# A fused attention and mixture-of-experts layer on one core: router positions, row fields and scattered stores moved to later steps of each batch

## The chip, the cores and the metric

The kernel runs on one core of one Trainium2 chip. The metric is the device time of one execution in microseconds (us). The kernel before takes 829.91 us (median of 3 runs, 829.55 to 831.52).

## The reference

The input x has 4 batches of 1024 tokens of 256 numbers, all in float32. The layer computes, in this order:

```
c_q = x @ W_DQ;  Q = [c_q @ W_UQ, rope(c_q @ W_QR)]            # 16 heads of 16 + 8
c_kv = x @ W_DKV; K = [c_kv @ W_UK, rope(x @ W_KR) for all heads]; V = c_kv @ W_UV
w = softmax(where(causal, clip(Q K^T, -80, 80), -inf) / sqrt(24))
x1 = layernorm(x + (w V) @ W_O)
probs = softmax(x1 @ Wg); the two best of 8 experts for each token, with their probabilities
out = layernorm(x1 + sum over the two experts of p * (relu(x1 W1[e] + b1[e]) W2[e] + b2[e]))
```

An expert is computed only for the tokens that chose it. So each token's row of x1 has to be sorted by expert before the experts run: the attention part counts, for every token and choice, its place in the expert's region of a scratch buffer, and stores the row there.

## The kernel before, in words

Each engine has its own instruction stream, written out in full; semaphores tie them together.

**Attention.** A batch (function `body` of each engine) is a list of 96 steps, called u below, in four groups of 24 (one group is four heads). A step is one key tile of 128 keys, two heads, and 512 queries. Steps 0 to 7 of a group work on the first 512 queries and steps 8 to 23 on the second; steps 0 to 7 and 16 to 23 of a group touch the causal diagonal. For each step ScalarE takes the exponential (L835), VectorE clips it (L1127), and on diagonal steps GpSimd masks it (`mask`, L1349). TensorE works in pairs of steps: at an even u it issues the scores of u and u+1 (L699), then the products with V (`pv`, L719) of the pair six steps earlier (LAG is 6), and then one smaller job. `pv` waits for the clip of both steps, or on diagonal steps for the mask of both. The exponential of step u needs the buffer of step u-8, so it waits for that pair's `pv`.

**Smaller jobs.** Beside the pairs run, at steps given by the tables `PLAN` and `PROJ_AT`: the projections of the next group's heads (`proj`, matmul L633, two VectorE evacuations L992 and L995, in steps 5 and 7 of each group, so at u = 53 and 55 in the third group), the transposes of the finished heads (`ot`, L638), and for the batch after, the transposes of x (`x_t`), the latent (`c_t`, L607, at u = 56 and 58) and the shared rope key (`kr`, L614 and L982, at u = 60 and 61).

**The router of the batch before.** While batch b runs, VectorE finishes the router of batch b-1 (only for b = 1, 2, 3; `late` in the code): `largest` and `experts_of` at u = 44 and 45, `gates_of` at 47, and from `POS_AT` on, which is 50: `loads_before` for half of the tiles at 50 and the other half at 51 (L1088), `positions` at 52 (L1093 to L1098), `send_off` at 53 (L1103 to L1114), which writes the four row fields beside each row of x1 and the destinations `pos`. In each step of VectorE's stream the order is: evacuations, router work, clip.

**The scattered stores.** GpSimd stores the rows of x1 of batch b-1 in 16 indirect DMAs (`scatter`, L1368), one for each tile and choice, at the steps of `SCATTER_AT`. The first waits for `pos`. In a step, the scatter stands ahead of the mask.

**The planner.** In the last batch VectorE also works out which expert each tile of 128 sorted rows belongs to (`plan_stage`, ten stages, one every third step from `PLAN_AT`, which is 56).

**The experts.** After the last pair of attention come 71 tiles, with the last batch's router woven into the first of them (`TAIL`). SyncE loads each tile's rows (`load_rows`, L489) and its up weights (L497). Ahead of the first load it waits for the planner's tables and for all 48 scattered stores of the batches 0 to 2. TensorE transposes the rows (L772), multiplies (L784, L795), and GpSimd adds the weighted rows to x1 by indirect DMA (L1401). SyncE also waits for the scattered stores in the batches 2 and 3, before it loads rows of x for the residual and the next batch.

Of the kernel before, what the change touches and what calls it, by code (L numbers as in the profile page):

```python
# [78 lines left out]
def is_diag(u):  # L79
    _, c, kt, _ = UNITS[u]  # L80
    return kt >= 4 * c
# [15 lines left out]
PROJ_AT = [4, 6]  # L97


RSTD_AT, NORM_AT, ROUTE_AT, EXP_AT, GATES_AT, POS_AT = 20, 22, 44, 46, 47, 50  # L100
PLAN_AT, PLAN_EVERY, PLAN_STAGES = 56, 3, 10
LAST_JOBS = {3 * PER_G + 16: ("at", 0), 3 * PER_G + 18: ("at", 1)}
SCATTER_AT = list(range(56, 64)) + list(range(80, 88))


def misc_jobs():
# [80 lines left out]
def tiles_of(h):  # L187

    return range(TILES) if h is None else range(h * TILES // 2, (h + 1) * TILES // 2)
# [7 lines left out]
def part(b, h, per_batch=1):  # L197

    if h is None:
        return (b + 1) * per_batch  # L200

    return b * per_batch + (h + 1) * max(per_batch // 2, 1)
# [23 lines left out]
def layer(nc, x, w_dq, w_uq, w_qr, w_dkv, w_uk, w_uv, w_kr, w_o, wg, w1, b1, w2, b2,  # L226
          c_ident, c_sel, c_rope, c_rope_q, c_tri, c_iota, out, dbg=None):
    ctx = ExitStack()
    with ctx:
# [201 lines left out]
        with nc.Block() as block:  # L431
# [907 lines left out]
            def _(pool):  # L1339
                chain = Tally()  # L1340

                def mask(b, u):

                    _, c, kt, _ = UNITS[u]
                    o = offset_in_chunk(c, kt)
                    pool.wait_ge(s_clip, b * NU + u + 1)
                    pool.nop(nofuse=True)
                    pp = p_sb[:, u % P_SLOTS, :, o:o + P]
                    nc.gpsimd.affine_select(out=pp, in_=pp, compare_op=ALU.is_ge, fill=0.0, base=0,  # L1349
                                            pattern=[[0, 2], [1, P]], channel_multiplier=-1).then_inc(s_mask, 1)  # L1350

                def rstd_of(b, h=None):

                    ts = span(h)
                    pool.wait_ge(s_stat, part(b, h, TILES))
                    pool.nop(nofuse=True)
                    nc.gpsimd.tensor_scalar(rstd[:, ts], mv[:, ts, 1:2], EPS, None, ALU.add).then_inc(c_pool, 1)
                    pool.wait_ge(c_pool, chain.next())
                    nc.gpsimd.tensor_tensor(rstd[:, ts], rstd[:, ts], expo[:, ts], ALU.pow).then_inc(s_rstd, 1)

                def scatter(b, n, h=None):

                    k, t = n % 2, n // 2
                    if t == tiles_of(h)[0] and k == 0:
                        pool.wait_ge(s_posr, part(b, h))
                        pool.wait_ge(s_x1, part(b, h, TILES))
                        pool.nop(nofuse=True)
                    nc.gpsimd.indirect_dma_start(  # L1368
                        out=xs_d, out_offset=bass.IndirectOffsetOnAxis(ap=pos[:, k, t:t + 1], axis=0),
                        in_=z[:, b % 2, t, :], in_offset=None).then_inc(s_scat, 16)  # L1370

                def body(b, late):
                    for u in range(NU):
                        if late and u == RSTD_AT:
                            rstd_of(b - 1)
                        if late and u in SCATTER_AT:
                            scatter(b - 1, SCATTER_AT.index(u))
                        if is_diag(u):
                            mask(b, u)

# [6 lines left out]
                for b in range(B):  # L1387
                    body(b, b > 0)
# [108 lines left out]
```

## Time and profile before

| | |
|---|---|
| the profiled execution | 829.1 us, of which the span from first to last instruction is 827.4 us |
| median of 3 runs | 829.91 us |
| TensorE (matmul) busy | 750.9 us, 91% of the span |
| VectorE busy | 477.8 us, 58% |
| ScalarE busy | 465.5 us, 56% |
| GpSimd busy | 320.5 us, 39% |
| chain that ended last | TensorE 74%, VectorE 9%, ScalarE 6%, issue 4%, GpSimd 3%, DMA 2% |
| mean granted TensorE clock | 0.981 |

The busy times are sums over the span; a share below 100% does not tell whether the engine held anyone up. The chain is followed back from the last instruction, at each step to whatever released it. Batch 0 runs from about 20 us, a batch takes some 125.5 us, and the experts start at about 511 us.

### The profile page before, as it was taken

Reading aid. Unit: us, or ns where it says so; the run is one execution under the profiler, and the core shown is the slowest. Engines: PE = TensorE matmul, PEld = TensorE weight load, DVE = VectorE, ACT = ScalarE, POOL = GpSimd, SP = SyncE. Lnnn points to the kernel's source line nnn. Section 1 sums busy time; section 2 is a strip of 40 time slices with the busy share of each in tenths; the row PEclk is TensorE's granted clock in tenths of the full one; section 3 lists DMA queues with packets and bytes.
Section 4 is the critical chain, followed back from the end, with each engine's and each line's share of the span. In section 5 each row is a group of like instructions: output and inputs, shape, how many; then the busy total and the mean of one; then the engine's idle time right before and its main releaser. Section 6 shows DMA issues by size and latency. Waiting matters only on the chain.

```text
span 827.4 us, 19775 instructions
## 1 busy us (share of the span) xinstructions
PE 750.9 (91%) x5787; PEld 432.6 (52%) x5788; DVE 477.8 (58%) x1466; ACT 465.5 (56%) x882; POOL 320.5 (39%) x445
## 2 busy tenths in 40 slices
PE   6898999999999999999999789999999999999930
PEld 3322333433333433333433224888999999999920
DVE  2565566687666787665687886356543333332334
ACT  2768667568658558668557674333434343434308
POOL 2132122042546041546141574235655443344435
PEclk9999999999999999999999999999999999999975
DMA  6002800010103010103010115477999888888758
GB/s 164 1 2 73 285 2 1 1 53 26 52 8 122 1 53 27 44 10 103 1 42 12 46 40 181 122 210 179 263 274 259 216 216 206 216 206 214 163 135 300
DMA packets 74253, 93.69 MB, mean 113 GB/s; under 512 B 9696, under 2 KB 53568, under 8 KB 74048
## 3 DMA queue, kind: packets, MB, share of 16 engines
q1 hardware_dynamic: 59488, 73.77, 28.6%
q0 software_dynamic: 13296, 17.83, 11.7%
q10 hardware_dynamic: 1392, 1.12, 0.5%
q8 instruction: 40, 0.66, 0.3%
q14 instruction: 37, 0.30, 0.1%
HBM read 65.30 MB, written 27.41 MB: 112 GB/s over the span
## 4 chain that ended last, share of the span: by engine, by line
PE 74%; DVE 9%; ACT 6%; issue 4%; POOL 3%; DMA 2%; SPq 1%; DVEq 0%; ACTq 0%; POOLq 0%
PE scores L699 16%; PE scores L784 14%; PE scores L795 14%; PE acc L719 11%; ACT p_sb L835 5%; PE misc L650 3%; PE scores L633 3%; DVE p_sb L1127 2%; PE misc L627 2%; PE scores L772 2%; PE misc L638 2%; PE misc L607 1%; DVE fst L1332 1%; POOL expert_in_scratch L1368 1%; PE misc L621 1%
## 5 line engine op out<-in xcount | busy, mean ns | idle before, releaser
L835 ACT ACTIVATE p_sb<-scores 128x1024 f32<-128x1024 f32 (+3 forms) x384 | 295.3, 816 | 143.8 <-PE scores L699 143.7
L1127 DVE TENSOR_SCALAR p_sb<-p_sb 128x1024 f32<-128x1024 f32 (+3 forms) x384 | 227.0, 604 | 109.0 <-ACT p_sb L835 105.6
L1349 POOL TENSOR_SCALAR_AFFINE_SELECT p_sb<-p_sb 128x256 f32<-128x256 f32 x256 | 111.8, 449 | 312.9 <-DVE p_sb L1127 312.9
L699 PE MATMUL scores<-heads 32*128 32x512 f32 (+3 forms) x1536 | 178.1, 532 | 22.3 <-ACT p_sb L835 19.4
L1401 POOL DMA_INDIRECT x_scratch<-x_in,dest x71 | 110.3, 1553 | 149.6 <-DMA x_scratch<-x_in,dest 68.7
L936 ACT ACTIVATE x_t<-scores,b_t 128x128 f32<-128x128 f32 x284 | 81.0, 368 | 147.8 <-PE scores L784 132.2
L719 PE MATMUL acc<-p_sb,v_aug 128*17 128x512 f32 (+3 forms) x1536 | 161.0, 491 | 0.0
L784 PE MATMUL scores<-x_t,w_sb 128*128 128x128 f32 x1136 | 138.6, 275 | 0.4 <-ACT x_t L927 0.4
L795 PE MATMUL scores<-w_sb,x_t 128*128 x568 | 134.5, 380 | 0.2 <-ACT x_t L936 0.2
L784 PEld LDWEIGHTS scores<-x_t,w_sb 128*128 128x128 f32 x1136 | 132.5, 192 | 0.7 <-ACT x_t L927 0.6
L1280 DVE TENSOR_TENSOR x_t<-scores,b_sb 128x256 f32<-128x256 f32 x71 | 30.2, 425 | 152.5 <-PE scores L795 119.1
L699 PEld LDWEIGHTS scores<-heads 32*128 32x128 f32 x1536 | 62.0, 183 | 102.1 <-ACT p_sb L835 67.8
L795 PEld LDWEIGHTS scores<-w_sb,x_t 128*128 128x128 f32 x568 | 102.5, 190 | 11.7 <-issue 0.6
L719 PEld LDWEIGHTS acc<-p_sb,v_aug 128*17 128x17 f32 x1536 | 25.6, 95 | 104.4 <-issue 65.5
L1368 POOL DMA_INDIRECT expert_in_scratch<-z,pos x64 | 71.5, 1117 | 19.2 <-issue 18.3
L633 PE MATMUL scores<-latent,wup 64*128 64x512 f32 x128 | 36.1, 641 | 4.9 <-DVE heads L995 4.9
L927 ACT COPY x_t<-scores 128x256 f32<-128x256 f32 x71 | 26.5, 374 | 9.9 <-PE scores L772 6.7
L650 PE MATMUL misc<-wo,attn_t 128*128 128x256 f32 x120 | 29.8, 391 | 0.3 <-DVE z L1014 0.3
L650 PEld LDWEIGHTS misc<-wo,attn_t 128*128 128x128 f32 x120 | 21.6, 189 | 13.1 <-issue 5.5
L992 DVE TENSOR_TENSOR heads<-scores,rope 128x512 f32<-128x512 f32 x32 | 22.0, 688 | 9.0 <-PE scores L633 7.7
L1287 DVE TENSOR_SCALAR x_in<-x_t,row_gate 128x256 f32<-128x256 f32 x71 | 26.4, 372 | 0.3
L638 PEld LDWEIGHTS misc<-ident,o_t 128*128 128x128 f32 x128 | 13.5, 140 | 25.1 <-issue 17.7
(168 smaller groups left out, 549.6 us busy)
## 6 DMA issues: line engine op xcount, KB each, us to landing
w_sb<-in_L_ffn_W_dram SPq DMA_DIRECT2D x79, 512.0 KB, 7.5
kr<-expert_in_scratch SPq DMA_DIRECT2D x36, 130.0 KB
latent<-expert_in_scratch SPq DMA_DIRECT2D x35, 130.0 KB
x_scratch<-z SPq DMA_DIRECT2D x4, 1024.0 KB, 4.5
p_sb<-x_scratch SPq DMA_DIRECT2D x8, 512.0 KB, 7.7
out_dram<-p_sb SPq DMA_DIRECT2D x8, 512.0 KB, 3.2
x_in<-in_L_attn_x_dram SPq DMA_DIRECT2D x12, 256.0 KB, 3.4
z<-in_L_attn_x_dram SPq DMA_DIRECT2D x3, 1024.0 KB, 5.4
```

What stands on the lines that cost most here:

```text
L633: mm = nc.tensor.matmul(bank, wup[rows, g].rearrange("p j d -> p (j d)"), latent[rows, c * CHUNK:(c + 1) * CHUNK], start=True, stop=True)
L650: mm = nc.tensor.matmul(misc[:, t * D:(t + 1) * D], attn_t[:, n % 2, dt, t * P:(t + 1) * P], wo[:, dt, :], start=dt == 0, stop=dt == DT - 1)
L699: mm = nc.tensor.matmul(scores[:, SCORES_AT[b, u + j // 2] % S_SLOTS, j % 2, o:CHUNK], heads[rows, g % 2, 1, kt * P:(kt + 1) * P], heads[r ...
L719: mm = nc.tensor.matmul(acc[QUAD * j:QUAD * j + DH + 1, o:CHUNK], v_aug[:, b % 2, kt, 4 * g + j, :], p_sb[:, (u + j // 2) % P_SLOTS, j % 2 ...
L784: mm = nc.tensor.matmul(ps_h[slot][:, f * P:(f + 1) * P], w1_sb[:, held, dt, f * P:(f + 1) * P], xs_t[:, slot, dt, :], start=dt == 0, stop ...
L795: mm = nc.tensor.matmul(ps_y[slot][:, 0:D], h_t[:, slot, f, :], w2_sb[:, e, f, :], start=f == 0, stop=f == FT - 1)
L835: nc.scalar.activation(p_sb[:, u % P_SLOTS, :, o:CHUNK], scores[:, SCORES_AT[b, u] % S_SLOTS, :, o:CHUNK], ACT.Exp, scale=SCALE).then_inc( ...
L936: out = nc.scalar.activation(h_t[:, slot, f, :], ps_h[slot][:, f * P:(f + 1) * P], ACT.Relu, bias=b1_t[:, bass.ds(e * FT + f, 1)])
L1127: nc.vector.tensor_scalar(pp, pp, EXP_LO, EXP_HI, ALU.max, ALU.min).then_inc(s_clip, 1)
L1349: nc.gpsimd.affine_select(out=pp, in_=pp, compare_op=ALU.is_ge, fill=0.0, base=0, pattern=[[0, 2], [1, P]], channel_multiplier=-1).then_in ...
L1368: nc.gpsimd.indirect_dma_start(out=xs_d, out_offset=bass.IndirectOffsetOnAxis(ap=pos[:, k, t:t + 1], axis=0), in_=z[:, b % 2, t, :], in_of ...
L1401: nc.gpsimd.indirect_dma_start(out=x1_d, out_offset=bass.IndirectOffsetOnAxis(ap=dest[:, held], axis=0), in_=y[:, held, :], in_offset=None ...
```

## The change

The router work of `loads_before`, `positions` and `send_off` moves seven steps later, from 50 to 53 to 57 to 60. The planner starts at 61 in place of 56, so its last stage is at 88 and no longer at 83. The 16 scattered stores were one a step at 56 to 63 and at 80 to 87; now two are at 62 and 63, and fourteen at 80 to 86, two a step.

```
-RSTD_AT, NORM_AT, ROUTE_AT, EXP_AT, GATES_AT, POS_AT = 20, 22, 44, 46, 47, 50
-PLAN_AT, PLAN_EVERY, PLAN_STAGES = 56, 3, 10
+RSTD_AT, NORM_AT, ROUTE_AT, EXP_AT, GATES_AT, POS_AT = 20, 22, 44, 46, 47, 57
+PLAN_AT, PLAN_EVERY, PLAN_STAGES = 61, 3, 10
-SCATTER_AT = list(range(56, 64)) + list(range(80, 88))
+SCATTER_AT = [62, 63] + [u for u in range(80, 88) for _ in range(2)][:14]
                     for u in range(NU):
                         if late and u == RSTD_AT:
                             rstd_of(b - 1)
-                        if late and u in SCATTER_AT:
-                            scatter(b - 1, SCATTER_AT.index(u))
+                        for m, at in enumerate(SCATTER_AT):
+                            if late and u == at:
+                                scatter(b - 1, m)
                         if is_diag(u):
                             mask(b, u)
```

## Rows read from the trace of the kernel before

**Rows 1.** Busy time by stretch: stretch, length, busy (instructions) of PE, PEld, DVE, ACT, POOL

```profile
120.00:220.00 100.00, 96.38 (x775) 37.02 (x773) 72.21 (x188) 68.69 (x100) 26.86 (x54) 1.00 0.06 20
```

**Rows 2.** Waits: who waited for whom, total us, times, longest

```profile
PE scores L633 <- DVE heads L995: 4.9, 3, 1.8
```

**Rows 3.** Timeline, batch 1, steps 51 to 58: start, length, instruction, idle before

```profile
205.14 0.85 DVE L1088 TENSOR_TENSOR load<-load,rk 128x8 f32<-128x8 f32 x4
...
206.50 0.22 DVE L1093 TENSOR_TENSOR where_<-rk,load 128x64 f32<-128x64 f32 x1
...
209.80 0.16 DVE L1103 TENSOR_SCALAR token<-token 128x8 f32<-128x8 f32 x1
209.94 1.13 PE L633 MATMUL scores<-latent,wup 64*128 64x512 f32 x4 [1.56 <-DVE heads L995]
...
210.98 0.17 DVE L1114 COPY load<-load 128x8 f32<-128x8 f32 x1
...
213.69 1.98 PE L607 MATMUL misc<-x_t,wdown 128*128 128x512 f32 x4 [0.19 <-DVE attn L1004]
```

**Rows 4.** Timeline, batch 1, steps 59 to 64

```profile
218.78 0.69 DVE L1127 TENSOR_SCALAR p_sb<-p_sb 128x1024 f32<-128x1024 f32 x1 [0.22 <-ACT p_sb L835]
...
222.02 0.42 DVE L982 TENSOR_TENSOR kr_part<-misc,rope_q 128x256 f32<-128x256 f32 x1
...
223.57 0.66 PE L638 MATMUL misc<-ident,o_t 128*128 128x128 f32 x4
...
227.25 0.41 POOL L1349 TENSOR_SCALAR_AFFINE_SELECT p_sb<-p_sb 128x256 f32<-128x256 f32 x1 [0.64 <-DVE p_sb L1127]
```

**Rows 5.** Timeline, batch 1, steps 80 to 95: first and last of 8 scatters, mask, pv(88)

```profile
245.55 1.53 POOL L1368 DMA_INDIRECT expert_in_scratch<-z,pos  x1 [0.28 <-issue]
...
255.58 1.34 POOL L1368 DMA_INDIRECT expert_in_scratch<-z,pos  x1 [0.30 <-issue]
...
256.94 0.41 POOL L1349 TENSOR_SCALAR_AFFINE_SELECT p_sb<-p_sb 128x256 f32<-128x256 f32 x1
...
260.98 1.05 PE L719 MATMUL acc<-p_sb,v_aug 128*17 128x512 f32 x8
```

**Rows 6.** All 64 scatters by source line: shortest/median/longest ns, first and last start

```profile
L1368 POOL DMA_INDIRECT expert_in_scratch<-z,pos x64: 956/1016/1623, 215.0 to 634.3; - x64
```

**Rows 7.** Timeline, batch 3 from step 80 and the first expert tiles

```profile
489.65 1.12 POOL L1368 DMA_INDIRECT expert_in_scratch<-z,pos  x1 [0.24 <-issue]
...
500.07 1.02 POOL L1368 DMA_INDIRECT expert_in_scratch<-z,pos  x1 [0.30 <-issue]
...
503.63 0.38 SPq L489 DMA_DIRECT2D kr<-expert_in_scratch  x1
...
504.43 1.70 PE L719 MATMUL acc<-p_sb,v_aug 128*17 128x512 f32 x16
...
516.07 0.44 PE L772 MATMUL scores<-ident,latent 128*128 128x128 f32 x2 [1.38 <-DMA latent<-expert_in_scratch]
```

**Rows 8.** VectorE in batch 3, steps 56 to 67: length, busy (instructions), clock, DMA

```profile
462.60:477.30 14.70, 13.20 (x36) 1.00 0.20 72
```

**Rows 9.** TensorE's last matmuls (timeline), then busy by stretch; granted clock third from last

```profile
790.46 1.99 PE L795 MATMUL scores<-w_sb,x_t 128*128 x8 [0.22 <-ACT x_t L936]
...
796.00:797.00 1.00, 0.00 (x0) 0.00 (x0) 0.00 (x0) 0.00 (x0) 0.39 (x1) 0.64 0.16 7
```

**Rows 10.** Groups by form: names, shapes, count, busy us, mean ns, idle before

```profile
L607 PE MATMUL misc<-x_t,wdown 128*128 128x512 f32 x24 | 11.9, 618 | 0.4 <-DVE attn L1004 0.4
...
L602 PE MATMUL misc<-ident,x_in 128*128 128x128 f32 x48 | 7.9, 286 | 0.0
...
L607 PE MATMUL scores<-x_t,wdown 128*128 128x512 f32 x8 | 5.0, 756 | 0.0
...
L602 PE MATMUL scores<-ident,z 128*128 128x128 f32 x16 | 3.7, 424 | 5.5 <-DMA wdown<-in_L_attn_W_DKV_dram 5.5
```

**Rows 11.** The add stores of the experts, same view

```profile
L1401 POOL DMA_INDIRECT x_scratch<-x_in,dest x71 | 110.3, 1553 | 149.6 <-DMA x_scratch<-x_in,dest 68.7 <-DVE x_in L1287 62.0 <-issue 14.7
```

## The prediction

> **What bounds the kernel now.** I read busy time by stretch first: in attention TensorE is busy 96.4 of 100 us [rows 1], so a batch is as long as TensorE's stream, and only what makes that stream wait counts. The waits view, read for TensorE, says what does. The wait that this change touches is the second heads projection of the third group, held by VectorE's evacuation of the first: 4.9 us in 3 waits [rows 2], one in each of the batches 1 to 3. The timeline of batch 1 shows why: VectorE works through the loads until 205.99 and the positions from 206.50, ahead of the clip of step 52 and the evacuation of step 53, and TensorE stands still for 1.56 us until 209.94 [rows 3]. GpSimd is busy only 27 of these 100 us [rows 1], but I read its order too, since the stores are moved past masks. In batch 1 its second eight scatters start at 245.55 to 255.58, and the mask of step 88 starts at 256.94, with no idle time before it [rows 5]: these eight just fill the gap between two runs of masks.
>
> **Part 1: router work away from steps 50 to 53.** Without the loads (2 times 0.85 us) and the positions (206.50 to about 208.23) [rows 3] VectorE reaches the first evacuation some 2 us or more earlier, and the projection need not wait. Worth: the 1.56 us in batch 1, 4.9 in all three [rows 2]. The latent matmul at step 56 waited 0.19 us for the evacuation of `ot` [rows 3]; there are two such waits, so 0.4 more. Sum 5.3 us gained, bounds 4.5 and 6. Late next in that place is nothing: the evacuation of `ot` only has to end by 213.5.
>
> **Part 2: router work onto steps 57 to 60.** The loads and positions make 3.4 us and `send_off` 1.35 us (209.80 to 211.15) [rows 3], no longer beside projections but beside full clips of 0.69 us. I lay them into batch 1: loads behind the clips of 56 and 57 hide in idle time; positions behind the clip of 58 put the clip of 59 from 218.78 [rows 4] to about 220.3; `send_off` ends near 222.4, and the rope key's evacuation slips from 222.02 to about 223.1, ending at 223.5. The job behind it in the same bank is at 223.57 [rows 4]. So it just fits; price 0, at most 0.3 a batch. A clip 1.5 us late is hidden too, as its `pv` comes six steps later. If that cover were gone, each late clip would cost what it is late.
>
> In batch 3 there is less room, since the planner sits there: VectorE is busy 13.20 of 14.70 us over steps 56 to 67 [rows 8]. The move brings 4.75 us in and pushes the planner's third and fourth stage out (8 small steps, about 1.5 us). 13.2 + 4.75 - 1.5 - 14.7 = 1.75 us too much. Three steps of lead take part of it; bounds 0 and 1.8, taken: 0.7 us.
>
> **Part 3: two scatters at 62 and 63.** `pos` is ready near 222.3, two scatters take about 2.8 us, and the mask of step 64 starts at 227.25 [rows 4]. Free by 2 us. Cost 0.
>
> **Part 4: fourteen scatters at 80 to 86.** This is the part that decides. All stand in GpSimd's queue ahead of the mask of step 88. Their pitch in batch 1 is (255.58 - 245.55)/7 = 1.43 us [rows 5], and nothing between them is a wait for another engine. From the same start the fourteenth starts at 245.55 + 13 x 1.43 = 264.2. The mask of 88 came 1.36 us after the start of the last scatter, so at 265.5, that of 89 ends at 266.4. `pv(88)` needs both and ran at 260.98 [rows 5]. Queued behind it on TensorE are the scores of the next batch, whose ScalarE work in turn needs the buffers that `pv(88)` frees. Nothing passes it. So TensorE stands still for 266.4 - 260.98 = 5.4 us, where the mask of 88 had been ready 3.6 us ahead. The pattern stands twice (batches 1 and 2, same distances to 0.1 us): 10.8 us. Bounds of the pitch: the shortest scatter with its gap of 0.30, 0.96 + 0.30 = 1.26 [rows 6, 5], gives 3.2 us of stall in place of 5.4; the add stores with the same gap, 1.55 + 0.30 = 1.85 [rows 11, 5], give 10.8. Taken: 1.43, the same instruction in the same place.
>
> In batch 3 the pitch is (500.07 - 489.65)/7 = 1.49 [rows 7]; the last scatter starts at 489.65 + 13 x 1.49 = 509.0, which is 8.9 us later. `pv(88)`, at 504.43, would wait until about 510.9, 6.5 us. But another wait ends later: SyncE's first load of expert rows, at 503.63, comes 3.56 us after the last scatter's start, and moves by the whole 8.9. In its train is the load on which TensorE already waited 1.38 us, until 516.07 [rows 7]. So the experts start 8.9 us late, not 6.5. The planner's last stage, now at step 88, is long past by then: cost 0. SyncE's waits for the stores in batches 2 and 3 end 8.6 us later, before loads of x that are first used some 40 us on: cost 0, as the rows of the next batch are first transposed at step 44.
>
> **The clock.** A stall of 5.4 us is longer than any that attention has. After its last matmul, ended at 792.45, TensorE had been idle 3.8 us when the granted clock went from 2.4 to 1.2 GHz: a mean of 0.64 in 796 to 797 puts the fall at 796.3 [rows 9]. It is one case. What a cold spell costs the opening shows: 16 transposes at 424 ns against 286 later are 3.7 against 2.6 us (busy time overlaps, so scaled), and 8 matmuls at 756 against 618 are 5.0 against 4.0 [rows 10]. About 2.0 us. In batch 3 it would hide in the 2.4 us that the row load is later still. Taken: it happens at one of the two stalls, 2.0 us, bounds 0 and 6. By the Trainium skill (TensorE: Matmul & The Clock Gate, Part 1: The HAM clock gate) the low clock is the resting state and activity lifts it; by that rule, with which rows 9 agree, the fall could come after each stall.
>
> **Sum.** -5.3 + 10.8 + 8.9 + 0.7 + 2.0 = +17.1 us. On the profiled execution, 829.1 us (span 827.4), that makes 846.2; the median is 0.8 above it, so 847.0.
>
> **Rivals.** (a) The fourteen scatters fit and the change is faster. It decides from a pitch of 1.02 us down: (260.98 - 0.82 - 1.36 - 245.55)/13. Then batches 1 and 2 lose nothing, in batch 3 the last scatter starts at 489.65 + 13.3 = 502.9, 2.8 us late, and the time is 829.9 - 5.3 + 2.8 = 827.4. For it: GpSimd is idle most of the time [rows 1]. Against it: no scatter of 64 is shorter than 0.96 us without its gap [rows 6]. The Trainium skill (DMA: Bandwidth & Descriptors, Anatomy of one DMA) speaks for this rival: it counts descriptor generation as small, many descriptors going out before their cost shows. By that rule a doubled rate costs GpSimd almost nothing; by the row each holds it for 1.43 us. I go by the row. Chance 0.03.
>
> (b) The clock falls in both batches 1 and 2: 829.9 + 15.1 + 4.0 = 849.0; or in neither: 845.0. These share the mechanism of the forecast and lie in its range; chance 0.3 and 0.25.
>
> (c) The indirect DMAs back up when fourteen come at once, to the pitch of the add stores, 1.85. Batches 1 and 2 stall 10.8 each, the experts start 13 x 1.85 - 10.4 = 13.6 late: 829.9 - 5.3 + 21.6 + 13.6 + 0.7 + 2.0 = 862.5. For it: the scatters move 128 rows of 260 numbers each, and never more than eight came in a row. Against it: 3.56 us from start to landing of the last of eight [rows 7] is two or three pitches, so none piles up. Chance 0.05.
>
> (d) The masks' delay is partly caught up: TensorE's jobs are fixed work, but the batch after a stall starts with ScalarE, VectorE and masks ahead, and small waits of attention go. Pitch near 1.26, no cold clock, nothing in batch 3's planner: 829.9 - 5.3 + 6.4 + 6.0 = 837.0. Chance 0.1.
>
> **How the numbers follow.** Forecast 847.0 with chance 0.27 for itself and 0.55 for its neighbours of (b). The range is 838 to 854: the low end near (d), the high end the forecast with the clock falling three times and the planner's upper bound, a little rounded. It leaves out (a), (c) and half of (d), under 0.2. A measurement of this kernel tells 0.3% (2.5 us) from no change. Faster by more than that 0.02, within it 0.03, slower 0.95.
>
> **What would show it.** Right: the wait on L995 is gone from TensorE; a new wait of `pv` (L719) for the mask (L1349) of some 5 us stands in the batches 1 and 2 at steps 88 to 94, with fourteen scatters 1.4 us apart ahead of it; the first load of expert rows moves some 8 us more than the rest of batch 3; total TensorE busy time stays. The granted clock after each stall shows that term. Wrong: a mask of step 88 within 2.5 us of its clip, or scatters at a pitch near 1.

## The result

The changed kernel takes 848.86 us (median of 4 runs, 848.31 to 849.16) against 830.02 us before. The ratio is 1.0212, with a 95% interval of 1.0177 to 1.0247. It is slower, by 18.8 us; 847.0 was forecast, 17.1 us slower. The profiled execution took 848.31 us, its span is 846.6 us and its mean granted clock 0.968 (before 0.981).

The page of the changed kernel, busy times:

```profile
PE 758.0 (90%) x5787; PEld 435.1 (51%) x5788; DVE 475.7 (56%) x1466; ACT 465.7 (55%) x882; POOL 315.5 (37%) x445
```

As many instructions as before, and VectorE and GpSimd are no busier. TensorE's busy time grew by 7.1 us, though its work is the same: a first sign of the clock. The waits of the changed kernel, TensorE alone (total us, times, longest):

```profile
PE scores L699 <- ACT p_sb L835: 19.4, 41, 1.1
PE acc L719 <- POOL p_sb L1349: 16.4, 3, 5.9
PE scores L602 <- DMA wdown<-in_L_attn_W_DKV_dram: 6.3, 1, 6.3
```

The row of [rows 2], three waits for the evacuation L995, is no longer in this list. In its place stands one of 16.4 us in three waits, of `pv` for the mask. The timeline of the changed kernel in batch 1, steps 54 to 62, answers to [rows 3]:

```profile
208.15 1.13 PE L633 MATMUL scores<-latent,wup 64*128 64x512 f32 x4
...
211.63 1.98 PE L607 MATMUL misc<-x_t,wdown 128*128 128x512 f32 x4
...
220.91 1.22 POOL L1368 DMA_INDIRECT expert_in_scratch<-z,pos  x1 [8.94 <-DVE pos L1112]
...
221.52 0.66 PE L638 MATMUL misc<-ident,o_t 128*128 128x128 f32 x4
```

Both projections follow without a wait, and so does the latent matmul. GpSimd now stands idle for 8.94 us until the destinations are there. `ot` at step 62 is not held up: the rope key's evacuation just fits, as was worked out. Then steps 80 to 95 of batch 1, the answer to [rows 5]:

```profile
243.49 1.53 POOL L1368 DMA_INDIRECT expert_in_scratch<-z,pos  x1 [0.28 <-issue]
...
262.44 0.96 POOL L1368 DMA_INDIRECT expert_in_scratch<-z,pos  x1 [0.30 <-issue]
263.41 2.90 POOL L1349 TENSOR_SCALAR_AFFINE_SELECT p_sb<-p_sb 128x256 f32<-128x256 f32 x8
...
264.24 1.91 PE L719 MATMUL acc<-p_sb,v_aug 128*17 128x512 f32 x8 [5.24 <-POOL p_sb L1349]
266.08 2.09 PE L699 MATMUL scores<-heads 32*128 32x512 f32 x8
```

Fourteen scatters, first to last start 18.95 us, then all eight masks in one piece, since their clips had long been done. `pv(88)` waits 5.24 us and then takes 1.91 us instead of 1.05. The scores behind it take 2.09 instead of 1.14: TensorE runs at its lower clock. Busy time by stretch of the changed kernel shows the fall (third from last: granted clock), in batch 1 and in batch 2:

```profile
262.00:263.00 1.00, 0.00 (x0) 0.00 (x0) 0.00 (x0) 0.00 (x0) 0.70 (x2) 0.86 0.31 116
263.00:264.00 1.00, 0.00 (x0) 0.00 (x0) 0.00 (x0) 0.00 (x0) 0.99 (x3) 0.50 0.09 33
...
269.00:270.00 1.00, 1.00 (x8) 0.42 (x4) 0.69 (x1) 1.00 (x2) 0.00 (x0) 0.72 1.06 367
...
392.00:393.00 1.00, 0.00 (x0) 0.00 (x0) 0.00 (x0) 0.00 (x0) 0.70 (x2) 0.72 0.26 96
...
399.00:400.00 1.00, 1.00 (x12) 0.13 (x8) 0.00 (x0) 0.49 (x1) 0.00 (x0) 0.87 1.08 381
```

The clock stands at 1.2 GHz from 262.7 to 269.6 in batch 1 and from 392.4 to 399.3 in batch 2. Of that, 5.3 and 3.7 us come after the end of the stall, at 264.2 and 395.6.

Batch 3 and the start of the experts, timeline of the changed kernel, the answer to [rows 7]:

```profile
481.69 0.66 PE L638 MATMUL misc<-ident,o_t 128*128 128x128 f32 x4 [0.87 <-DVE b_t L1161]
...
501.03 1.23 POOL L1368 DMA_INDIRECT expert_in_scratch<-z,pos  x1 [0.16 <-issue]
...
518.54 0.96 POOL L1368 DMA_INDIRECT expert_in_scratch<-z,pos  x1 [0.30 <-issue]
...
520.34 3.19 PE L719 MATMUL acc<-p_sb,v_aug 128*17 128x512 f32 x16 [5.92 <-POOL p_sb L1349]
...
522.03 0.37 SPq L489 DMA_DIRECT2D kr<-expert_in_scratch  x1
...
533.83 0.44 PE L772 MATMUL scores<-ident,latent 128*128 128x128 f32 x2 [0.72 <-DMA latent<-expert_in_scratch]
```

To see where the time went, I take one event of each batch, the matmul of the router's ranks (L677, at step 48 of batches 1, 2 and 3), and the first and last second matmul of the experts (L795). The stretches between them, in us, from the profiled executions:

| kernel | batch 1 to 2 | 2 to 3 | 3 to first expert | experts | last L795 to end |
|---|---|---|---|---|---|
| before | 125.51 | 125.52 | 65.43 | 272.33 | 36.94 |
| changed | 131.31 | 130.68 | 72.39 | 273.72 | 36.99 |
| difference | +5.80 | +5.16 | +6.96 | +1.39 | +0.05 |

With -0.16 ahead of the first event this is the 19.2 us between the two spans. These stretches repeat from kernel to kernel to a few hundredths where nothing differs, much better than whole runs: on the chips used for the experiments the kernel before ran 63 times, from 827.9 to 838.1 us, with a median of 831.0. The mean granted clock goes along with that: 0.982 in the shortest of these runs, 0.977 in most near the median, 0.972 in the longest. So the experiments below are read by the stretches as well as by their medians; but a stretch stands for one execution, and where the clock falls may differ in the next one.

### The profile page after: what moved, and what is told of

It reads as the page before. It is cut to its first block, busy times and chain, and to the rows that moved or that the text cites. A ratio compares the mean times of both kernels' runs of the same rounds, so it can differ in the third digit from the quotient of the medians.

```text
span 846.6 us, 19775 instructions
## 1 busy us (share of the span) xinstructions
PE 758.0 (90%) x5787; PEld 435.1 (51%) x5788; DVE 475.7 (56%) x1466; ACT 465.7 (55%) x882; POOL 315.5 (37%) x445
## 4 chain that ended last, share of the span: by engine, by line
PE 77%; ACT 6%; DVE 6%; issue 4%; POOL 3%; DMA 2%; SPq 1%; DVEq 0%; ACTq 0%; POOLq 0%
PE scores L699 18%; PE scores L784 14%; PE scores L795 14%; PE acc L719 13%; ACT p_sb L835 5%; PE scores L633 3%; PE misc L650 3%; PE misc L638 2%; PE misc L627 2%; PE scores L772 2%; DVE p_sb L1127 1%; PE misc L607 1%; DVE fst L1332 1%; PE misc L602 1%; PE misc L621 1%
## 5 line engine op out<-in xcount | busy, mean ns | idle before, releaser
L1349 POOL TENSOR_SCALAR_AFFINE_SELECT p_sb<-p_sb 128x256 f32<-128x256 f32 x256 | 109.6, 443 | 309.2 <-DVE p_sb L1127 309.2
L699 PE MATMUL scores<-heads 32*128 32x512 f32 (+3 forms) x1536 | 180.0, 537 | 22.2 <-ACT p_sb L835 19.4
L719 PE MATMUL acc<-p_sb,v_aug 128*17 128x512 f32 (+3 forms) x1536 | 164.8, 502 | 16.4 <-POOL p_sb L1349 16.4
L795 PE MATMUL scores<-w_sb,x_t 128*128 x568 | 134.5, 380 | 0.2 <-ACT x_t L936 0.2
L795 PEld LDWEIGHTS scores<-w_sb,x_t 128*128 128x128 f32 x568 | 102.5, 191 | 11.6 <-issue 0.6
L1368 POOL DMA_INDIRECT expert_in_scratch<-z,pos x64 | 68.8, 1075 | 43.9 <-DVE pos L1112 25.5
L927 ACT COPY x_t<-scores 128x256 f32<-128x256 f32 x71 | 26.5, 375 | 9.6 <-PE scores L772 6.4
L880 ACT COPY o_t<-acc 128x512 f32<-128x512 f32 x32 | 19.0, 593 | 14.6 <-PE acc L719 14.6
```

Source lines behind the costliest of these rows:

```text
L699: mm = nc.tensor.matmul(scores[:, SCORES_AT[b, u + j // 2] % S_SLOTS, j % 2, o:CHUNK], heads[rows, g % 2, 1, kt * P:(kt + 1) * P], heads[r ...
L719: mm = nc.tensor.matmul(acc[QUAD * j:QUAD * j + DH + 1, o:CHUNK], v_aug[:, b % 2, kt, 4 * g + j, :], p_sb[:, (u + j // 2) % P_SLOTS, j % 2 ...
L795: mm = nc.tensor.matmul(ps_y[slot][:, 0:D], h_t[:, slot, f, :], w2_sb[:, e, f, :], start=f == 0, stop=f == FT - 1)
L1368: nc.gpsimd.indirect_dma_start(out=xs_d, out_offset=bass.IndirectOffsetOnAxis(ap=pos[:, k, t:t + 1], axis=0), in_=z[:, b % 2, t, :], in_of ...
```

## The experiments

My theory was that of the prediction: the price is the number of scattered stores that stand ahead of a mask in GpSimd's queue, less the slack of the mask; the moved router work is a gain; and the clock adds to the stall. The rivals: the moved router work costs something itself; GpSimd is too full around step 80 in whatever order; the low clock costs nothing.

The edits are shown shortened, against the changed kernel if nothing else is said. The kernel before took 831.9 us (median) beside the first four runs, 831.21 beside the next four, 830.18 beside the last two.

**Router work alone.**

```
-SCATTER_AT = [62, 63] + [u for u in range(80, 88) for _ in range(2)][:14]
+SCATTER_AT = list(range(56, 64)) + list(range(80, 88))
```

> The changed kernel, but the scattered stores back at steps 56 to 63 and 80 to 87, so that only the router work of VectorE and the planner are moved. Theory (the price of the change is the order of GpSimd's queue): the first eight stores now wait for the destinations until about 221, run 11.3 us at a pitch of 1.41 to 1.43, and hold the masks of steps 64 and 65 until about 233, where TensorE's product for step 64 had been issued at 230.2: a stall of 3 us in each of the batches 1 to 3, none at step 88. With the 5.7 us gained at the projections and 0.9 us lost in batch 3's VectorE queue that is 830.0 - 5.7 + 0.9 + 9 = 834. The clock should not fall (the stall is shorter than the 3.8 to 4.1 us of idleness that the falls so far came after). Rival (the moved router work itself costs, by late clips in steps 57 to 60): the loss stays near that of the change, 845 or more, and the waits are for VectorE, not for the mask.

Measured: 837.04 us, ratio 1.006 (1.0036 to 1.0085). The stretches are 127.17, 125.74, 71.26, 273.88. The timeline of this kernel, the three products of step 64:

```profile
232.70 1.52 PE L719 MATMUL acc<-p_sb,v_aug 128*17 128x512 f32 x8 [2.08 <-POOL p_sb L1349]
...
359.87 1.05 PE L719 MATMUL acc<-p_sb,v_aug 128*17 128x512 f32 x8 [2.07 <-POOL p_sb L1349]
...
483.78 1.91 PE L719 MATMUL acc<-p_sb,v_aug 128*17 128x512 f32 x8 [3.76 <-POOL p_sb L1349]
```

The stall moved from step 88 to step 64, as expected, and at 2.1 us is smaller than the 3 expected. It is for the mask, not for VectorE. From batch 2 to 3 the stretch is 125.52 - 1.9 + 2.07 = 125.7, and 125.74 was measured: with the stall taken out, the moved router work costs nothing there and gains 1.9 us. What I expected wrongly is the clock. It had not taken 3.8 us of idle time in the changed kernel either, where it fell 2.1 us into the stall of batch 2. Here it fell in batch 1 and in batch 3, and not in batch 2, though batches 1 and 2 have the same stall; 127.17 against 125.74 is its price, 1.4 us.

**Stores alone.**

```
-GATES_AT, POS_AT = 47, 57;  PLAN_AT = 61
+GATES_AT, POS_AT = 47, 50;  PLAN_AT = 56
```

> The changed kernel with the router work back at steps 50 to 53 and the planner at 56, so that only the stores are moved (2 and 14). Theory: both stalls stand at once. The projection waits again 1.6 to 1.8 us for VectorE in each of three batches (5.7 us more than in the changed kernel, with what hangs on it), the masks of step 88 wait as in the changed kernel, and the 0.9 us of the late bias copy go: 848.9 + 5.7 - 0.9 = 853.7. Rival (the loss comes from the moved router work together with the stores, for instance stores started later): under 848.

Measured: 853.33 us, ratio 1.0234 (1.0178 to 1.0291), stretches 133.31, 133.96, 72.52. The waits of this kernel, TensorE alone:

```profile
PE acc L719 <- POOL p_sb L1349: 15.8, 3, 5.3
...
PE scores L633 <- DVE heads L995: 4.9, 3, 1.8
```

Both waits stand in it at once. From batch 1 to 2 it is 2.0 us longer than the changed kernel, which is the gain of the moved router work. From 2 to 3 it is 3.3 us longer. The timeline of this kernel shows the rest, at the second projection of batch 2:

```profile
344.21 1.92 PE L633 MATMUL scores<-latent,wup 64*128 64x512 f32 x4 [1.56 <-DVE heads L995]
```

The projection took 1.13 us after the same wait in [rows 3] and takes 1.92 here: behind a stall of only 1.56 us the clock fell. Moving the router work is a gain, moving the stores is the loss.

**The same fourteen stores, one a step from 80 to 93.**

```
-SCATTER_AT = [62, 63] + [u for u in range(80, 88) for _ in range(2)][:14]
+SCATTER_AT = [62, 63] + list(range(80, 94))
```

> The changed kernel with the last fourteen stores one a step, at 80 to 93, so that six of them stand between the masks of steps 88 to 93 and no longer ahead of all. The work of GpSimd is the same. Theory: what costs is how many stores stand ahead of each mask. Masks 88 and 89 are ready in time, those of 90 to 93 are 1.1 and 1.4 us late, together 2.6 us a batch and in pieces too short for the clock to fall. Batches 1 and 2 give back 5.2 - 2.6 us of stall and 2.5 and 1.8 us of low clock each, the start of the experts stays where it is: 848.9 - 9.5 = 839. Rival (GpSimd is simply too full there, the sum of its work in steps 80 to 95 sets the time): no change, 848 to 849.

Measured: 841.08 us, ratio 1.0117 (1.0059 to 1.0174); stretches 125.73, 125.73, 74.06, 272.17. The timeline of this kernel, batch 1:

```profile
262.11 0.84 PE L719 MATMUL acc<-p_sb,v_aug 128*17 128x384 f32 x8 [0.91 <-POOL p_sb L1349]
...
265.53 0.63 PE L719 MATMUL acc<-p_sb,v_aug 128*17 128x256 f32 x8 [1.13 <-POOL p_sb L1349]
```

GpSimd does the same work between step 80 and the next batch, but the stall of 5.24 us is now two of 0.91 and 1.13, near the 1.1 and 1.4 expected. 125.51 - 1.9 + 2.04 is 125.65, and 125.73 was measured, so the clock did not fall either. The rival of a GpSimd that is simply too full falls: it would have left 131 here. Batch 3 does not gain but loses (74.06 against 72.39): its last store starts 1.8 us later after the router's ranks than in the changed kernel, and there the last store counts.

**Filling the stall: nine matmuls, then five.** To tell the stall from the clock, TensorE was given work of no use while it waited, in the batches 1 and 2.

```
+                        if late and nxt and u == NU - 2:
+                            pe.wait_ge(*last[-1])
+                            for _ in range(9):      # 5 in the second kernel
+                                nc.tensor.matmul(misc_bank[:], ident[:], heads[:, 0, 0, 0:CHUNK], start=True, stop=True)
                         if u >= LAG:
```

> The changed kernel with nine more matmuls of 128x512 (about 4.5 us, their result unused) on TensorE ahead of the product of step 88 in the batches 1 and 2, in the time in which it stands still for the masks. It separates the stall from the clock. Theory (after the stall the low clock costs 2.5 us in batch 1 and 1.8 us in batch 2): the granted clock stays at 1.00 there, the products after the stall take 1.05 us and not 1.9, and 4.3 us come back: 844.6. In batch 3, without the filler, the clock falls as before. Rival (the low clock costs nothing, as ScalarE or something else sets the pace after the stall): 848.9 or more.

Measured: 851.34 us, ratio 1.0205 (1.0148 to 1.0262), not the 844.6 expected. The stretches are 131.54 and 131.53. I had taken a filler at 0.5 us, by L607 in [rows 10]. But a row counts records, and each of these matmuls leaves two: the two of a latent job stand as x4 and 1.98 us in [rows 3]. The timeline of this kernel shows the nine fillers (L733; the lines behind it stand four higher than in the other kernels) as x18:

```profile
258.37 7.99 PE L733 MATMUL misc<-heads,ident 128*128 128x512 f32 x18
266.29 1.05 PE L719 MATMUL acc<-p_sb,v_aug 128*17 128x512 f32 x8
267.27 1.14 PE L699 MATMUL scores<-heads 32*128 32x512 f32 x8
```

They run 0.89 us each and end 2.7 us after the masks, so they cost about what they save. But `pv(88)` takes 1.05 us and the scores 1.14, the full speed. The run with five was to settle it.

> The changed kernel with five matmuls of 128x512 (0.89 us each, 4.4 us, result unused) ahead of the product of step 88 in the batches 1 and 2; nine of them had taken 8.0 us, 2.7 us longer than the stall. Five fit into the stall of 5.2 us. Theory: the clock stays at 1.00 and the low clock's cost goes: from router work to router work 128.9 us in both batches (125.5 - 1.9 + 5.25), against 131.3 and 130.7 in the changed kernel, and 4.2 us less in all than it: 844.7 beside a kernel before of 830. Rival (low clock costs nothing): 131 as in the changed kernel.

Measured: 845.23 us, ratio 1.018 (1.0151 to 1.0209). The stretches are 128.92 and 128.92, where 128.9 was expected. The timeline of this kernel, batch 1:

```profile
259.69 4.56 PE L733 MATMUL misc<-heads,ident 128*128 128x512 f32 x10
265.01 1.05 PE L719 MATMUL acc<-p_sb,v_aug 128*17 128x512 f32 x8 [0.76 <-POOL p_sb L1353]
```

So of the changed kernel's 131.31 and 130.68 the low clock is 2.4 and 1.8 us; the rest of its loss in these batches is the stall. The rival that the low clock costs nothing falls.

**Six and ten.**

```
-SCATTER_AT = [62, 63] + [u for u in range(80, 88) for _ in range(2)][:14]
+SCATTER_AT = list(range(58, 64)) + list(range(80, 88)) + [87, 87]
```

> The changed kernel with six stores at steps 58 to 63 and ten at 80 to 87 (three of them at 87). Theory (a mask may be late by the 3.6 us that its product comes after it, and only what goes beyond that stalls TensorE): six stores from 221 end at 229.5, masks 64 and 65 at 230.3, against the product at 230.2: no stall or 0.1 us. Ten from 243.5 end at 257.6, masks 88 and 89 at 258.4, against 258.9: no stall. The clock does not fall. From router work of one batch to that of the next: 125.5 - 1.9 = 123.6 us (before 125.5, changed 131.3 and 130.7). In batch 3 the first load of expert rows comes two pitches, 2.8 us, later, less the gain of 1.8, plus 0.9 for the late bias copy. In all 830 - 5.7 + 0.9 + 2.8 = 828. Rival (every store added ahead of step 88 costs its pitch, no slack): 2 x 1.4 us a batch more, 125.0 or more from batch to batch and 831 in all.

Measured: 832.4 us, ratio 1.0012 (0.9994 to 1.003); stretches 123.90, 123.90, 70.37, 273.71. The timeline of this kernel, step 88 of batch 1:

```profile
259.98 1.05 PE L719 MATMUL acc<-p_sb,v_aug 128*17 128x512 f32 x8 [0.23 <-POOL p_sb L1349]
```

Two stores more than the kernel before has ahead of step 88 cost 0.2 us and not 2.9: there is slack, and the rival without it (125.0) falls. What remains is batch 3: masks 64 and 88 are late by 0.9 and 1.1 us, the rows come later, TensorE waits 2.8 us for them (1.4 in the kernel before), and the clock falls twice, behind that wait and at 465.6. The timeline of this kernel at the first of the two falls:

```profile
465.26 1.85 PE L699 MATMUL scores<-heads 32*128 32x512 f32 x8 [0.88 <-ACT p_sb L835]
467.04 1.91 PE L719 MATMUL acc<-p_sb,v_aug 128*17 128x512 f32 x8
```

The kernel before has the same wait of 0.88 us (at 469.72) without a fall behind it. All this takes back what the projections give.

**Between the evacuations.** The wait of the projection needs no seven steps. Here the router work goes just behind the two evacuations, and the stores stay where they were.

```
-POS_AT = 57 (loads 57, 58; positions 59; fields 60);  PLAN_AT = 61;  stores 2 and 14
+POS_AT = 53 (loads 53, 54; positions 56; fields 57);  PLAN_AT = 59;  stores at 56..63 and 80..87
```

> Stores at their old steps, 56 to 63 and 80 to 87. The router work is moved only as far as it takes to let the two evacuations of the projections pass: loads at steps 53 and 54, positions at 56, row fields at 57, planner from 59. Theory: the wait of the projection goes as in the changed kernel, the destinations are ready near 215, the first eight stores end at 226.5 and masks 64 and 65 at 227.3, three us ahead of their product, and step 88 is as before. 123.6 us from batch to batch, 830 - 5.7 = 824.3, up to 0.9 more for batch 3's VectorE queue. Rival (the loads between the two evacuations make the second late, and the latent matmul waits): 828 or more.

Measured: 828.11 us, ratio 0.9961 (0.9945 to 0.9976): faster than the kernel before. Stretches 123.63, 123.61, 66.90, 273.78: the batches as expected, batch 3 not. Its row in this kernel's timeline:

```profile
475.53 1.91 PE L719 MATMUL acc<-p_sb,v_aug 128*17 128x512 f32 x8 [2.08 <-POOL p_sb L1349]
```

In batch 3 the first eight stores do not fit ahead of step 64, since without the jobs for a next batch its steps are shorter: counted from the router's ranks, the masks are done after 26.5 us, where the product was due after 24.5, and in the batches 1 and 2 after 27.3. And the clock falls again.

With nine stores in the first run and seven in the second (`SCATTER_AT = list(range(56, 64)) + [63] + list(range(80, 87))`):

> As the one before, with nine stores at 56 to 63 (two at 63) and seven at 80 to 86. Theory: masks 64 and 65 are ready near 228.7, still 1.5 us ahead of their product, so attention is as in the kernel before this one; the last store of batch 3 is one pitch, 1.4 us, earlier, and with it the load of rows for which TensorE waited 1.4 us at the start of the experts: up to 1.3 us more, 823.0. Rival (that wait has another cause, the queue of weight loads): no difference between the two.

Measured: 828.99 us, ratio 0.9975 (0.9958 to 0.9992); stretches 123.92, 123.61, 67.13, 272.16. The wait for rows at the start of the experts is gone from TensorE's list, as expected. But in batch 3 the ninth store makes the stall at step 64 3.2 us, where I had only reckoned with batch 1; 823.0 was expected. Not better.

With positions at 55 and row fields at 56, and eight and eight stores:

> The kernel with the router work between and behind the evacuations of the projections, each part of it one step earlier where it can be: loads at 53 and 54, positions at 55 (behind the second evacuation), row fields at 56; stores at the old steps, 8 and 8. In the kernel before this one, batch 3 lost 2.1 us to the masks of step 64, since its steps are shorter and its VectorE queue fuller, and the clock fell behind it. Theory: the destinations come some 1 us earlier, the stall of batch 3 shrinks to 1 us, and 1 to 3 us come back, depending on the clock: from the router work of batch 3 to the first expert tile 64.5 to 66 us, against 66.9. Batches 1 and 2 stay at 123.6. In all 826 beside a kernel before of 831. Rival (positions ahead of the latent matmul hold the second batch of evacuations up): batches of 124 or more.

Measured: 827.65 us, ratio 0.9966 (0.9941 to 0.9992); stretches 123.64, 123.61, 64.72, 274.14. The stall in batch 3 is 1.1 us and without a fall; 64.72 lies in the range of 64.5 to 66.

The same with seven and nine stores (`list(range(57, 64)) + list(range(80, 88)) + [87]`):

> As the one before, with seven stores at 57 to 63 and nine at 80 to 87 (two at 87). Theory: seven no longer reach the masks of step 64 in batch 3, nine stay inside the 3.6 us of slack of step 88 in the batches 1 and 2 (9 x 1.41 + 243.7 + 0.8 = 257.2 against 259): 123.6 each. In batch 3 the first expert rows come one pitch, 1.4 us, later than with eight. Stretch from router work to first expert tile about 65.2. Rival (the stores of batch 3 set the start of the experts in any case): 64.5 + 1.4 or more, slower than the kernel with eight.

Measured: 827.94 us, ratio 0.9982 (0.9957 to 1.0007); stretches 123.62, 123.62, 65.01, 274.17. The stall at step 64 of batch 3 is 0.65 us, not gone. The clock fell at 491.5, again behind a wait of 0.88 us. TensorE lost 1.6 us by it, most of which was hidden, since the rows for the experts came later still (wait 0.23 us, against 1.06 in the kernel with eight and eight). The intervals of these four kernels overlap; by the stretches the one with eight and eight and the earlier positions is the best in attention (311.97 us over three stretches, against 316.46 before and 334.38 in the changed kernel).

## Why the prediction was right

**Part 1** said 5.3 us gained. The kernels with the router work just behind the evacuations, where nothing else is late in batch 2, show 123.6 us a batch against 125.5, which is 1.9 each; in the changed kernel's third batch the second projection starts 1.8 us sooner against the steps around it. 5.6 us in all, in the place and by the wait that were named.

**Part 2** priced the moved work at 0 in batches 1 and 2, and 123.6 bears it out. For batch 3 it took 0.7 us; 0.87 was measured. The overload was right, the way it came out was not foreseen: not as a late clip but as the copy of the biases (L1161), which `ot` waits for.

**Part 3**: two stores fit; no product waited for the mask of step 64.

**Part 4** said a pitch of 1.43 us, `pv(88)` late by 5.4 us, twice, and 8.9 us at the start of the experts. Measured: pitch (262.44 - 243.49)/13 = 1.46, stalls 5.24 and 5.25. In batch 3 the term was mis-sized: I took the pitch of the eight stores before, 1.49, and the fourteen ran at (518.54 - 501.03)/13 = 1.35, the last six at 0.96 us each and 0.30 between them. Only the last three ran while the other engines stood still, so what made them short is not shown. So the burst from first to last store grew by 7.1 us (17.5 against 10.4) and not by 8.9. But it also began 1.5 us later against TensorE's steps, as the scores of step 80 moved by 9.9 us (487.56 to 497.47) and the first store by 11.4. I had priced the planner's move at 0 once the stores are placed. Its seventh stage now stands at step 79, ahead of the clip on which the last mask before the stores waits (VectorE's timeline of the changed kernel):

```profile
498.66 0.49 DVE L1217 TENSOR_TENSOR plan<-iota,tile_expert 128x328 f32<-128x328 f32 x1
499.18 0.50 DVE L1219 TENSOR_TENSOR plan<-plan 128x328 f32<-128x328 f32 x1
499.71 1.71 DVE L1127 TENSOR_SCALAR p_sb<-p_sb 128x256 f32<-128x256 f32 x3
```

That mask is at 500.14, the first store at 501.03. Other kernels confirm a part of this: from the scores of step 80 to the first store behind them it is 2.09 us in the kernel before, 2.91 in two kernels with the planner at 61 too (router work alone, six and ten) and 2.14 with the planner at 59 (between the evacuations), but 3.56 here. So 0.8 us goes with the planner; the rest is not placed. The stretch from batch 3 to the experts grew by 6.96 = -1.8 + 0.9 + 7.9 us, and 7.9 is 1.5 + 7.1 less 0.7, as the rows that TensorE waits for were there 15.3 us after the start of the last store and not 16.0 (518.54 to 533.83, 500.07 to 516.07). I had 8.9: one term too large, one left out. That the rows and not `pv(88)` set the start of the experts was right by a narrow margin: held by the stall of 5.92 us and by the low clock behind it, TensorE came to the rows only 0.72 us ahead of them.

**The clock** was forecast to fall at one of the two stalls, 2.0 us, with rival (b) that it falls at both. It fell at both, for 2.4 and 1.8 us: the price of one fall was near, though it came from other work, the opening; the count was wrong and (b)'s right. By TensorE: Matmul & The Clock Gate of the Trainium skill (Part 1: The HAM clock gate), where the low clock is the resting state and activity lifts it, the fall could come after each stall, and here it came with all three. What I built the count on, 3.8 us of idleness until the fall in [rows 9], was no threshold: in batch 2 idle time began at 390.3 and the clock fell at 392.4, and waits of 0.9 to 2.1 us were followed by a fall in some batches and not in others.

**Not in the sum**: 1.4 us in the experts. Timeline of the changed kernel, then of the kernel before, at the same place:

```profile
579.56 0.60 PE L677 MATMUL misc<-hots,tri 128*128 128x32 f32 x4 [2.03 <-DVE hots L1074]
580.00 0.53 PE L772 MATMUL scores<-ident,latent 128*128 128x128 f32 x2
580.33 3.50 PE L784 MATMUL scores<-x_t,w_sb 128*128 128x128 f32 x16
```

```profile
562.04 0.60 PE L677 MATMUL misc<-hots,tri 128*128 128x32 f32 x4 [2.04 <-DVE hots L1074]
562.48 0.41 PE L772 MATMUL scores<-ident,latent 128*128 128x128 f32 x2
562.74 1.95 PE L784 MATMUL scores<-x_t,w_sb 128*128 128x128 f32 x16
```

The same wait of 2.0 us, once with a fall of the clock behind it (3.50 us for the same 16 matmuls) and once without. That is no work of the change. Every kernel has this wait. Eight of the twelve show the fall behind it (the changed kernel, router work alone, stores alone, nine fillers, six and ten, between the evacuations, one step earlier, seven and nine), and their experts take 273.7 to 274.2 us. The kernel before, the one store a step and the nine and seven show none, and take 272.2 to 272.3. The kernel with five fillers takes 275.11: it has a fall behind an earlier, shorter wait, and a wait of 0.80 us ahead of that which the kernel before lacks. Its timeline (lines four higher again):

```profile
555.61 0.41 PE L670 MATMUL misc<-ident,lg_t 128*128 128x128 f32 x2 [0.80 <-DVE lg_t L1028]
...
557.55 0.93 PE L657 MATMUL misc<-ident,z 128*128 128x128 f32 x4 [1.09 <-DVE lg L1034]
...
558.70 3.15 PE L788 MATMUL scores<-x_t,w_sb 128*128 128x128 f32 x16
```

The sum by its terms, predicted and measured: gain -5.3 and -5.6; two stalls 10.8 and 10.5; the start of the experts 8.9 and 7.9; batch 3's VectorE queue 0.7 and 0.9; the clock in batches 1 and 2 2.0 and 4.2; experts nothing and 1.4. Together 17.1 and 19.3, against 19.2 between the spans. So the mechanism was right, and the terms that missed are the count of falls (2.2 us too low), the experts (1.4 left out) and the start of the experts (1.0 too high); the last made up for a part of the others. Of the rivals, (a) fell with the pitch: it decides from 1.02 us down, and 1.46 was measured. DMA: Bandwidth & Descriptors of the Trainium skill (Anatomy of one DMA) counts descriptor generation as small; here each 128-row scatter held GpSimd for 0.96 to 1.53 us and 0.30 us more to the next, and no run tells how much of that is descriptor generation. (c) fell too: the scatters did not back up but ran faster at the end. (d) did not come: with five fillers, and so without the low clock, a batch took 128.92 us, which is 123.6 and the whole stall.

## What to carry to other kernels

In an engine's strict queue, count for each waiting consumer how much work stands ahead of its instruction and how much slack it has; up to the slack an added instruction is nearly free, beyond it each costs about its pitch. Here two more stores ahead of a mask cost 0.2 us, six more cost 5.2, and the same fourteen interleaved with the masks cost 2.0. And move work only as far as it takes: three or four steps gained all that seven did, and left the stores where they were hidden in the batches 1 and 2, and nearly in batch 3. When the last item of a queue gates the next stage, count that end as well, since interleaving does nothing for it.

## What the runs showed of the hardware

A stall of TensorE costs more than its length. In this kernel a stall of 5.2 us was followed by work at 1.2 GHz that cost another 1.8 to 2.4 us. Waits of 0.9 to 2.1 us were followed by a fall in some cases (1.4 us behind a stall of 2.1) and not in others, at the same place and with the same length, so the length alone does not decide it. The price follows the work that meets the low clock: 2.4 us where 5.3 us of it came after the stall, 1.8 us where it was 3.7. Matmuls that did nothing useful, run inside the stall, kept the clock at 2.4 GHz and gave that part back.

The indirect store's hold on GpSimd was not constant: in the changed kernel 0.96 to 1.53 us with the other engines busy, and a steady 0.96 in the seven scatters that ran with VectorE and ScalarE idle. Busy engines alone do not make it long: in batch 3 it was 0.96 us too, from 505.62, with VectorE busy 89% of the time.
